# The softmax bias taken straight from the mask: keys scaled by minus the softmax scale

## The edit

The keys' rotation tables carry minus the softmax scale: ScalarE multiplies the swapped halves by it while it copies them, and VectorE multiplies by a scaled cosine table that GpSimd makes once. GpSimd also negates the mask once. The masked scores are then the negative of what the exponential needs, their row minimum is the exponential's bias, and the exponential has the scale -1. The shift instruction and its semaphore are gone; the exponential waits for the mask. The memset ahead of each pair writes its own column of `gap`.

```diff
 def exp_pair(g, j, p):
-    act.wait_ge(shift_ready, g * 16 + (4 * j + p + 1))
+    act.wait_ge(scores_masked, g * 16 + (4 * j + p + 1))
...
-        last = nc.scalar.activation(s, s, ACT.Exp, bias=shift[:, j % 2, b:b + 1], scale=SM_SCALE,
+        last = nc.scalar.activation(s, s, ACT.Exp, bias=row_min[:, j % 2, b:b + 1], scale=-1.0,
 def k_swap(t, use, rope_use, in_bank=None):
-    copy(k_sin[0:half, t, :], src[half:D, :])
-    copy(k_sin[half:D, t, :], src[0:half, :]).then_inc(k_swapped, 1)
+    nc.scalar.activation(k_sin[0:half, t, :], src[half:D, :], ACT.Copy, scale=-SM_SCALE)
+    nc.scalar.activation(k_sin[half:D, t, :], src[0:half, :], ACT.Copy, scale=-SM_SCALE)\
+        .then_inc(k_swapped, 1)
# GpSimd, before the loop
 wq_low(0, 1)
+pool.wait_ge(rope_tables_in, 16 * 2)
+nc.gpsimd.tensor_scalar(cos_key[:, :], cos_sb[:, :], -SM_SCALE, None, ALU.mult).then_inc(cos_key_ready, 1)
 for b in range(QB, BLOCKS):
     block_rstd(b, b + 1)
...
-pool.wait_ge(rope_tables_in, 16 * 2)
 k_rope(0, 0, 0)
 k_low(0, 1)
+pool.wait_ge(tables_in, 16 * TABLES)
+nc.gpsimd.tensor_scalar(band_sb[:, :], band_sb[:, :], -1.0, None, ALU.mult).then_inc(band_ready, 1)
# VectorE
 def mask_pair(g, j, p):
-    nc.vector.memset(gap[:, :], 0.0)
+    nc.vector.memset(gap[:, 4 * j + p:4 * j + p + 1], 0.0)
...
-            in1=band_sb[:, 2 * P - w:2 * P], scale=1.0, scalar=LOWEST, op0=ALU.add, op1=ALU.max,
-            accum_out=row_max[:, j % 2, b:b + 1])
+            in1=band_sb[:, 2 * P - w:2 * P], scale=1.0, scalar=HIGHEST, op0=ALU.add, op1=ALU.min,
+            accum_out=row_min[:, j % 2, b:b + 1])
-def shift_pair(g, j, p):
-    n = g * 16 + (4 * j + p + 1)
-    dve.wait_ge(scores_masked, n)
-    nc.vector.tensor_scalar(shift[:, j % 2, 2 * p:2 * p + 2], row_max[:, j % 2, 2 * p:2 * p + 2],
-                            -SM_SCALE, None, ALU.mult).then_inc(shift_ready, 1)
 def k_cos(t, rope_use, in_bank=None):
-    TT(k_rot[:, t, :], proj_bank(t, in_bank)[:, :], cos_sb[:, :], ALU.mult)\
+    TT(k_rot[:, t, :], proj_bank(t, in_bank)[:, :], cos_key[:, :], ALU.mult)\
```

## The computation

```python
q = _rope(q, pos); k = _rope(k, pos)
scores = einsum('bqhgd,bshd->bhgqs', qg, k) * sm_scale       # sm_scale = 128 ** -0.5
allowed = (j <= i) & (j > i - 128)
scores = where(allowed, scores, finfo.min)
attn = softmax(scores, axis=-1)
out = einsum('bhgqs,bshd->bqhgd', attn, v)
x = x + out @ wo
x = x + ffn(layernorm(x))
```

## Where the time went without the edit

| what | value |
|---|---|
| device time, median of three runs | 796.75 us |
| profiled execution, first to last instruction (its own device time isn't listed apart) | 792.6 us |
| mean granted TensorE clock | 0.989 |
| TensorE (PE) busy | 734.8 us, 93% |
| VectorE (DVE) busy | 629.0 us, 79% |
| ScalarE (ACT) busy | 423.0 us, 53% |
| GpSimd (POOL) busy | 291.2 us, 37% |
| chain that ended last | PE 37%, DVE 34%, ACT 14%, issue 12% |
| of it the shift, line 992 | 3% |
| one shift: shortest, median, longest | 168, 169, 1167 ns |
| exponentials' wait for a shift | 153.1 us, 58 times |
| a normalisation on GpSimd beside a long shift | 1.46 us from 421.36 |

### One profiled run, no edit

One profiled execution on the slowest core, in us unless ns is written; L12 is line 12 of the kernel. 1 busy time (PEld: TensorE's weight loads), 2 busy tenths in 40 slices (PEclk: granted clock), 3 DMA queues, 4 the chain that ended last, 5 costly groups with the idle time before them and its releaser, 6 DMA issues.

```text
span 792.6 us, 13381 instructions
## 1 busy us (share of the span) xinstructions
PE 734.8 (93%) x4112; PEld 627.2 (79%) x4112; DVE 629.0 (79%) x1706; ACT 423.0 (53%) x1087; POOL 291.2 (37%) x256
## 2 busy tenths in 40 slices
PE   7978999998999999998999899998999899969978
PEld 6867788887788788887788788887788788858756
DVE  6789987699777997699777997699768996696763
ACT  3566764385545764386445764376446763353320
POOL 6422652247201742246202741255202740322620
PEclk8999999999999999999999999999999999999989
DMA  6010101001100101011100101010100110020011
GB/s 236 28 41 14 55 28 40 14 15 67 40 0 13 53 26 40 13 38 42 40 13 0 53 26 40 13 53 26 40 13 0 40 41 1 1 81 26 1 41 67
DMA packets 15147, 28.08 MB, mean 35 GB/s; under 512 B 1808, under 2 KB 2064, under 8 KB 14992
## 3 DMA queue, kind: packets, MB, share of 16 engines
q1 hardware_dynamic: 15120, 27.75, 10.7%
HBM read 25.64 MB, written 2.10 MB: 35 GB/s over the span
## 4 chain that ended last, share of the span: by engine, by line
PE 37%; DVE 34%; ACT 14%; issue 12%; ACTq 1%; DMA 1%; DVEq 0%; SPq 0%; POOL 0%
PE ob L386 6%; PE ob L388 6%; PE ob L387 6%; DVE probs L1006 6%; ACT probs L699 5%; DVE rope_cos L1037 5%; DVE probs L982 4%; ACT rope_sin L693 4%; DVE shift L992 3%; DVE rope_sin L1026 3%; PE pj L386 3%; PE pj L387 2%; PE pj L388 2%; PE ob L446 2%; DVE oT_lo L1048 2%
## 5 line engine op out<-in xcount | busy, mean ns | idle before, releaser
L699 ACT ACTIVATE probs<-probs,shift 128x256 f32<-128x256 f32 (+1 forms) x256 | 120.9, 475 | 153.7 <-DVE shift L992 153.1
L882 POOL TENSOR_TENSOR wq_lo<-wq_raw,wq_hi 128x512 fp32r<-128x512 f32 x32 | 55.5, 1735 | 309.1 <-ACT wq_hi L693 309.1
L386 PE MATMUL pj<-xT_hi,wq_hi 128*128 128x512 f32 x256 | 105.5, 412 | 2.3 <-POOL wq_lo L882 2.3
L386 PE MATMUL ob<-wo_hi,oT_hi 128*128 128x512 f32 x240 | 95.8, 399 | 6.8 <-DVE oT_lo L1048 6.1
L388 PE MATMUL pj<-xT_hi,wq_lo 128*128 128x512 f32 x256 | 100.3, 392 | 0.0
L387 PE MATMUL pj<-xT_lo,wq_hi 128*128 128x512 f32 x256 | 100.0, 391 | 0.0
L388 PE MATMUL ob<-wo_hi,oT_lo 128*128 128x512 f32 x240 | 93.7, 390 | 0.0
L387 PE MATMUL ob<-wo_lo,oT_hi 128*128 128x512 f32 x240 | 93.5, 390 | 0.0
L693 ACT ACTIVATE rope_sin<-pj 64x512 f32<-64x512 f32 x128 | 75.9, 593 | 27.2 <-PE pj L388 25.3
L982 DVE CUSTOM_DVE_ANT_0 probs<-sc,band_sb 128x256 f32<-128x256 f32 (+1 forms) x256 | 89.2, 385 | 0.3 <-issue 0.3
L1063 DVE TENSOR_TENSOR resid<-ob,resid 128x512 f32<-128x512 f32 x60 | 41.2, 687 | 53.3 <-PE ob L388 52.7
(11 more groups left out here) (176 smaller groups left out, 1961.9 us busy)
## 6 DMA issues: line engine op xcount, KB each, us to landing
wq_raw<-in_wq SPq DMA_DIRECT2D x32, 256.0 KB, 2.6
wo_raw<-in_wo SPq DMA_DIRECT2D x32, 256.0 KB, 2.8
resid<-in_x SPq DMA_DIRECT2D x8, 256.0 KB, 5.1
wk_raw<-in_wk SPq DMA_DIRECT2D x8, 256.0 KB, 3.4
wv_raw<-in_wv SPq DMA_DIRECT2D x8, 256.0 KB, 2.9
layer_out<-k_rot SPq DMA_DIRECT2D x8, 256.0 KB, 2.0
probs<-in_w_base SPq DMA_DIRECT2D x1, 1024.0 KB, 4.9
ag_sb<-in_a_gate SPq DMA_DIRECT2D x1, 274.0 KB, 5.4
```

What stands on the lines that cost most here:

```text
L386: nc.tensor.matmul(bank_cols, lhs[0], rhs[0], start=start, stop=False)
L699: last = nc.scalar.activation(s, s, ACT.Exp, bias=shift[:, j % 2, b:b + 1], scale=SM_SCALE, accum_out=row_sum[:, j % 2, b:b + 1])
L882: nc.gpsimd.tensor_tensor(lo, raw, hi.bitcast(F32), ALU.subtract).then_inc(lo_ready, 1)
```

## A guess before measuring

VectorE and ScalarE were taken to bound the kernel where the change acts. Of the shift line's 24 us on the chain, 60 to 70% was kept, 16 us, giving 780 us, range 766 to 793 with 8 chances in 10.

## Timing with the edit

The edit saved 3.8% of the run time.

The kernel after takes 766.28 us (764.54 to 768.16) against 796.75 us: a ratio of 0.9618, 95% interval 0.9598 to 0.9637, 30.5 us less. The profiled execution took 766.31 us, its span 764.5 us against 792.6 us, at the same mean granted TensorE clock of 0.989. (The spans are those of one execution each, 28.1 us apart; the 30.5 us lie between the medians of four.)

A forecast was written before the change was run, and what follows sets the result against it.

The forecast's parts named there:

- the drain: VectorE around each mask pair: emptying of about 0.1 us per pair, which may add some 5 us to the gain.
- the long shifts on the chain: Shifts on VectorE stretched to over 1.1 us while GpSimd normalises; both shown, 1.12 and 1.18 us, stand on the chain.
- the discount: TensorE's next waits absorb part of the gain, so 60 to 70% of 24 us is kept, 16 us.
- the shift line's 24 us: The removed VectorE shift instructions hold 3% of the chain of waits that ended last, 24 us.
- The delay passing to the next operation: The shift's delay from GpSimd may partly pass to the normalisation or the rotation's addition between SBUF tiles; no size given.
- The prediction's way to the other side: Exponentials and normalisations stretch beside GpSimd, TensorE gains nothing, GpSimd starts later: 800 us; slower by over 0.3%: 0.04.
- What was added: Two GpSimd instructions before the loop, in gaps of a few us: at most 1 to 2 us, probably hidden.

## Looking back

### Why the prediction was right, and where its sum was off

The prediction forecast 780 us, 766 to 793, and faster with 9 chances in 10; the kernel took 766.28 us. The way and the mechanism were right. That the time fell inside the range is luck: it lies 0.28 us above the lower end, and the gain was 30.5 us where 16.75 us had been forecast.

**The main cause.** A shift of 2 elements per partition, on VectorE between two SBUF tiles, stood still while GpSimd ran an instruction (up to 1.17 us, against a median of 0.17 us), and held up both the exponential that needed it and every VectorE instruction behind it. With a tensor_scalar copy put back in the shift's place, everything else as in the kernel after, the kernel took 796.16 us: the whole gain is that instruction's. With the same copy made by a reduction, which GpSimd does not hold up (all 128 took 154 to 158 ns), it took 780.25 us. So 15.9 us of 29.9 were standing behind GpSimd, and 14.0 us were the plain instruction of 0.155 us with the drain of VectorE around it: two masks with the reduction between them begin 0.63 us apart, without it 0.35 us. The prediction had named both parts, the long shifts on the chain and the drain. It had put the long shifts down to GpSimd's normalisation; that holds for 9 of the 46 that took over 0.2 us, and 36 stood behind GpSimd's subtractions for the low parts of weights.

The Trainium skill says in "SBUF — State Buffer", section "Who interferes with whom", that VectorE and GpSimd share a pair of SBUF ports which the first to issue holds for its whole instruction, that a tensor_scalar can take that pair, that a VectorE instruction with two inputs in SBUF contends with a GpSimd instruction that reads SBUF, and that a tensor_reduce on trn2 never contends. The trace agrees: all 46 stretched shifts ended 0.02 to 0.04 us after the GpSimd instruction that ran beside them, the 48 reductions that began beside one took no longer than the others, and a GpSimd subtraction that came 0.10 us behind VectorE's addition took 1.74 us where it took 1.30 us ahead of it.

**The step that was off is the discount.** The prediction put the shift line's 24 us on the chain and about 5 us for the drain. It then kept only 60 to 70% of the 24, since TensorE would absorb a part in its next wait, and left the 5 out of its sum. The undiscounted 24 + 5 = 29 us is within 1.5 us of what was measured, 30.5 us. So close an agreement is partly chance: the 24 come from a rounded 3%, and the 5 were an estimate.

The stretches of a pass show it better. Cut where GpSimd normalises each head, a pass of the loop has four stretches, 88.36 us before and 84.84 us after. The first, with the long output projections, took 32.86 us before and 32.84 us after; the chain ran through TensorE there, so it held none of the shift's time on the chain. In the second and fourth the chain ran through VectorE and ScalarE, and they lost 1.65 and 1.42 us. Each has one long shift on the chain, of 1.11 and 1.17 us. The reduction that stood in its place took 0.155 us, 0.96 and 1.02 us less, and with it the two stretches were 0.96 and 1.01 us shorter than with the shift: nothing of the long shifts' time behind GpSimd was absorbed. The chain already leaves out what lay off the path; a second discount needs a wait that takes the time back, and in these two stretches none did. Of the rest, the unstretched shifts, the fourth stretch gave back less than the second, 0.41 against 0.69 us. In the kernel after, the chain runs through TensorE for some 10 of its 16.6 us, so TensorE probably absorbed a little there; no run shows it.

**The delay passing to the next operation** happened in one place only. In the third stretch of a pass the long shift, 1.14 us, was free: with the shift's instruction put back for the first two of each head's four pairs only, the long ones among them, the kernel took 785.82 us but that stretch 20.26 us, as without them (20.25). VectorE's normalisation behind it runs beside GpSimd's key rotation either way; its four instructions took 3.80 us before and 3.96 us after, and the mask behind them began 9.55 us into the stretch in both. Elsewhere next to nothing was passed on: VectorE's normalisations rose from 506 to 516 ns on average, the rotation's addition stayed at 1016 ns (1010 before), its sine product fell from 721 to 680 ns. The prediction's way to the other side, 800 us because these operations would stretch instead, did not come.

**What was added** was said to be 1 to 2 us and probably hidden. The scaled cosine table took GpSimd 1.53 us and the negated mask 1.19 us, once each; the first mask began at 32.43 us against 31.92 us. ScalarE's swapped key copies took 590 to 596 ns with the scale and 593 ns without. With the copy in the shift's place and all of this left in, the kernel took 796.16 us beside 796.77 us for the kernel before, so it is nil within the interval (1.8 us less to 0.6 us more).

**Which of the two held-up engines mattered more** was not part of the prediction, and the theory formed on it afterwards fell. With the shift's instruction in place but the exponential not waiting for it, 782 us were expected and 793.78 us measured. An early exponential regained 0.5 us in each of two stretches of a pass, but the second mask pair still stood behind the instruction, and in a third a rotation addition slid behind a GpSimd instruction, took 1.07 us longer, and the stretch became 1.24 us longer. So in those two stretches most of the cost of 1.65 and 1.42 us lay in VectorE's queue; the split over the whole kernel stays open, since this run moved the collision too.

### What to carry to other kernels

A small VectorE instruction's price is read from the spread of its durations (168, 169, 1167 ns here), not from its size: a mean of 407 ns, more than twice the median, was the sign that it waited inside its own busy time, and what it waited for was found by looking at GpSimd in the timeline at one long instance. Here the step could be folded into a neighbour's operand and scale, and all of it was gained; a form of the instruction that GpSimd does not hold up kept half of the gain, 16 of 30 us, with one line changed. And a share of the chain is already a share on the path: start from all of it, together with the drain around it, and discount only where a stretch is seen to be bounded by another engine, as the first one of the pass was here.

### What the runs showed of the hardware that was not expected

- Two elements per partition are enough to be held up: a tensor_scalar of 128 x 2 took 1.11 us beside a GpSimd instruction of 1.46 us, while masks of 128 x 256 with one operand in PSUM took 0.42 us beside a GpSimd instruction of the same kind and length.
- 0.1 us decided who waited. The same addition of two SBUF tiles took 0.68 us when it began 0.10 us ahead of a GpSimd subtraction (which then took 1.74 us) and 1.75 us when it began 0.10 us behind it (1.30 us). Where the order had turned so, that stretch of the pass of 88 us was 1.24 us longer; part of it fell on a second addition, 1.60 us for 0.69 us.
